# Experts in tiles of two blocks and of one, instead of two blocks throughout

**Profiler page.** The page is one execution under the profiler, slowest core; times in us unless marked ns, Lnnn a source line. Parts: engine busy times, 40 slices in busy tenths (PEclk is TensorE's granted clock), DMA queues, the critical chain, the costliest instruction groups (busy, mean ns, idle before and its releaser), DMA issues. The chain is left out here.

```text
span 3214.2 us, 36160 instructions
## 1 busy us (share of the span) xinstructions
PE 2630.9 (82%) x12152; PEld 1732.2 (54%) x12152; DVE 2440.5 (76%) x2295; ACT 1481.2 (46%) x2212; POOL 1057.8 (33%) x625
## 2 busy tenths in 40 slices
PE   5879889897988665699999459989889749999970
PEld 2334334343433222599999424444444339999970
DVE  1399999999999996677777467888877566777755
ACT  1554454445454331288888422131311018888850
POOL 0155555556555563422222311121000032222216
PEclk8999999899999887699999779999999859999995
DMA  3244456444545542377676511020101016767656
GB/s 107 60 132 142 129 142 151 125 146 127 149 129 141 146 130 82 112 241 236 229 234 231 173 55 46 19 73 8 58 0 39 13 64 224 233 233 232 238 162 189
DMA packets 285779, 432.28 MB, mean 134 GB/s; under 512 B 28592, under 2 KB 186544, under 8 KB 285696
## 3 DMA queue, kind: packets, MB, share of 16 engines
q1 hardware_dynamic: 250848, 373.60, 39.0%
q0 software_dynamic: 13632, 37.24, 3.4%
q10 hardware_dynamic: 21216, 20.45, 1.8%
HBM read 385.02 MB, written 46.20 MB: 134 GB/s over the span
## 5 line engine op out<-in xcount | busy, mean ns | idle before, releaser
L548 POOL TENSOR_TENSOR mam_w<-mam_w,mam_bc 128x1024 f32<-128x1024 f32 x256 | 601.1, 2348 | 587.2 <-DVE mam_wp L447 587.2
L574 PE MATMUL mam_yacc<-mam_w,keep_ident 128*128 128x512 f32 x1024 | 529.1, 643 | 146.3 <-POOL mam_w L548 132.9
L453 DVE TENSOR_TENSOR_SCAN mam_w<-mam_dA,mam_wp 128x1024 f32<-128x1024 f32 x256 | 585.5, 2287 | 38.1 <-ACT mam_dA L359 8.8
L1502 PE MATMUL mix_bank<-mix_prod,keep_ident 128*128 128x512 f32 x1024 | 465.9, 613 | 77.5 <-DVE mix_prod L1383 42.0
L1035 PE MATMUL ex_hp<-ex_xTs,ex_w1s 128*128 128x256 f32 x3744 | 461.7, 282 | 11.6 <-issue 7.8
L1035 PEld LDWEIGHTS ex_hp<-ex_xTs,ex_w1s 128*128 128x128 f32 x3744 | 453.8, 191 | 12.8 <-issue 8.2
L1035 PE MATMUL ex_yp<-ex_w2s,ex_hids 128*128 128x256 f32 x3744 | 458.7, 282 | 0.7 <-DVE ex_w2s L995 0.7
L1035 PEld LDWEIGHTS ex_yp<-ex_w2s,ex_hids 128*128 128x128 f32 x3744 | 444.8, 189 | 1.1 <-DVE ex_w2s L995 1.1
L574 PEld LDWEIGHTS mam_yacc<-mam_w,keep_ident 128*128 128x128 f32 x1024 | 191.1, 199 | 442.2 <-POOL mam_w L548 239.3
L925 POOL DMA_INDIRECT ex_xin<-s_h,keep_source x156 | 197.2, 1264 | 674.7 <-PE ex_tp L1045 645.2
L359 ACT ACTIVATE mam_dA<-mam_delta,mam_a_neg 128x511 f32<-128x511 f32 x512 | 332.8, 711 | 165.5 <-DVE mam_w L453 164.7
(11 more groups left out here) (220 smaller groups left out, 2671.2 us busy)
## 6 DMA issues: line engine op xcount, KB each, us to landing
ex_w<-in_w SPq DMA_DIRECT2D x156, 1024.0 KB, 6.0
mam_bc<-s_bc SPq DMA_DIRECT2D x256, 512.0 KB, 4.7
s_ybuf<-ex_y ACTq DMA_DIRECT2D x78, 256.0 KB, 3.9
ex_b<-in_b SPq DMA_DIRECT2D x78, 128.0 KB, 5.8
mam_x<-in_x SPq DMA_DIRECT2D x8, 512.0 KB, 6.4
mam_xres<-in_x SPq DMA_DIRECT2D x8, 512.0 KB, 7.5
mam_rep<-s_modrow SPq DMA_DIRECT2D x8, 512.0 KB, 8.2
s_x<-mam_x SPq DMA_DIRECT2D x8, 512.0 KB, 5.7
```

The costliest lines, as they stand in the source:

```text
L453: nc.vector.tensor_tensor_scan(w[q % 4][:, :, :].rearrange("p m t -> p (m t)"), dA[q % 4][:, :, :].rearrange("p m t -> p (m t)"), wp[:, :, ...
L548: nc.gpsimd.tensor_tensor(w[q % 4][:, :, :], w[q % 4][:, :, :], cn, ALU.mult).then_inc(hc_ok.sem, 1)
L574: ins = nc.tensor.matmul(yacc[:, m, :], ident[:, :], w[q % 4][:, m, :], start=fresh, stop=(q % NS == NS - 1))
L1502: mm = nc.tensor.matmul(bank[:, b0 + i, :], ident[:, :], prod[n % 4][:, 512 * i:512 * (i + 1)], start=a, stop=z)
```

**Old kernel.**

| | before |
|---|---|
| time, median of 3 (range) | 3216.71 us (3214.51 to 3226.32) |
| the profiled execution's time | 3216.36 us |
| its span | 3214.2 us |
| TensorE matmul busy | 2630.9 us (82%) |
| VectorE busy | 2440.5 us (76%) |
| ScalarE busy | 1481.2 us (46%) |
| GpSimd busy | 1057.8 us (33%) |
| 1400 to 1500 us (experts of layer 0): TensorE, VectorE, ScalarE busy | 100.00, 71.34, 82.68 us |
| 2800 to 2900 us (experts of layer 1): TensorE, VectorE, ScalarE busy | 100.00, 71.31, 81.19 us |
| 2600 to 2640 us (route of layer 1): TensorE, VectorE, GpSimd busy | 22.17, 34.56, 22.62 us |
| granted TensorE clock in these three stretches (1.00 is 2.4 GHz) | 1.00, 1.00, 0.54 |

**Task.**

```python
gates = softmax(xf @ Wg.T); topw, topi = top_k(gates, 2)      # layer 0: rows over the cap are dropped
h = gelu(einsum('ecd,edh->ech', buf, W1) + b1, approximate=False)   # 256 -> 1024
y = einsum('ech,ehd->ecd', h, W2) + b2                              # 1024 -> 256
out[t] = sum over k of topw[t, k] * y[expert(t, k), position(t, k)]  # a token's two rows
# layer 1: the same experts' form, weights divided by their sum, no cap
```

**Patch.** Each expert's rows are now rounded up to 128 (one block). There are 71 blocks instead of 78, in 32 tiles of two blocks (256 rows) and 7 of one (128 rows), still 39 tiles. Every fifth tile, from the fifth on, is a single. Within a single the up matmuls have 128 columns instead of 256 and the down product, the row gather, the Gelu, the splits and the store cover one block; weights and biases are loaded and split as before. Route computes counts, ends and places for pairs and for singles: ranks from an expert's last pair on jump to the place of its single. The loop's body holds ten tiles instead of two.

```diff
-NTILES = (K * T + E * (TS - 1)) // TS
-SLOTS = NTILES * TS
+BLOCKS = (K * T + E * (P - 1)) // P
+PAIRS = K * T // TS
+SINGLES = BLOCKS - 2 * PAIRS
+NTILES = PAIRS + SINGLES
+SLOTS = BLOCKS * P
+COLS = BLOCKS + BLOCKS % 2
+SINGLE = 4
...
-            link(V.tensor_scalar(cnt[:, :], inc[:, :, K * NT - 1], cap, None, ALU.min))
...
+            link(V.tensor_scalar(cnt2[:, 0, :], inc[:, :, K * NT - 1], cap, None, ALU.min))
+            link(V.tensor_scalar(cnt2[:, 1, :], inc[:, :, K * NT - 1], cap, float(P), ALU.min, ALU.subtract))
...
+            link(V.tensor_scalar(first[:, :], end[:, 1, E - 1:E], 2.0, 2.0 * PAIRS, ALU.mult, ALU.max))
+            lone_at, pair_at = base[:, 0, :], base[:, 1, :]
+            link(V.tensor_scalar(lone_at, lone_at, first[:, 0:1], None, ALU.add))
+            link(V.tensor_scalar(turn_at[:, :], lone_at, float(BLOCKS), -float(BLOCKS - 2 * PAIRS + 2), ALU.is_ge, ALU.mult))
+            link(V.tensor_tensor(lone_at, lone_at, turn_at[:, :], ALU.add))
+            link(V.tensor_tensor(jump[:, :], pair_at, pairs, ALU.add))
+            link(V.scalar_tensor_tensor(jump[:, :], jump[:, :], -2.0, lone_at, ALU.mult, ALU.add))
+            link(V.tensor_scalar(jump[:, :], jump[:, :], float(P), None, ALU.mult))
+            link(V.tensor_scalar(turn_at[:, :], pairs, float(TS), None, ALU.mult))
+            link(V.tensor_scalar(pair_at, pair_at, float(TS), None, ALU.mult))
...
-            link(V.tensor_tensor(tot[:, :, :], hotc, wide(base[:, :], K * NT), ALU.mult))
+            link(V.tensor_tensor(tot[:, :, :], rank[:, :, :], wide(turn_at[:, :], K * NT), ALU.is_ge))
+            link(V.tensor_tensor(tot[:, :, :], tot[:, :, :], wide(jump[:, :], K * NT), ALU.mult))
+            link(V.tensor_tensor(tot[:, :, :], tot[:, :, :], wide(pair_at, K * NT), ALU.add))
+            link(V.tensor_tensor(tot[:, :, :], tot[:, :, :], hotc, ALU.mult))
...
+        def tile(i, m):
+            lone, times = m % 5 == SINGLE, 2 if m % 5 == SINGLE else 8
+            idx = m // 5 if lone else 4 * (m // 5) + m % 5
+            count = (lambda per, k: k) if i is None else (lambda per, k: i * per + k)
+            return Tile(count(10, m), m % 2, count(5, m // 2), 1 if lone else SB, count(times, idx),
+                        count(times, PAIRS + idx if lone else idx), m, i)
...
         def tiles(eng, body):
...
-            with eng.Fori(1, (NTILES - 2) // 2) as i:
-                body(i * 2 + 1, 1, i)
-                body(i * 2 + 2, 0, i + 1)
...
+            with eng.Fori(0, (NTILES - 3) // 10) as i:
+                for m in range(3, 13):
+                    body(tile(i, m))
...
-                        mm = product(hp[i][:, m % 2, :], [(lambda s, k=k: w1s[par][:, s, k, m * P:(m + 1) * P],
-                                                           lambda s, k=k: xTs[par][:, s, k, :]) for k in range(KD)])
+                        mm = product(hp[i][:, m % 2, 0:P * t.blocks], [(lambda s, k=k: w1s[par][:, s, k, m * P:(m + 1) * P],
+                                                           lambda s, k=k: xTs[par][:, s, k, 0:P * t.blocks]) for k in range(KD)])
...
-                for s in range(SB):
+                for s in range(t.blocks):
                     mm = product(yp[par][:, s, :], [(lambda i, m=m: hids[par][:, i, m, s * P:(s + 1) * P],
                                                      lambda i, m=m: w2s[par][:, i, m, :]) for m in range(MH)])
```

More of the change, by code:

```diff
@@ L11 @@
+from collections import namedtuple
 from contextlib import ExitStack
@@ L43 @@
 UNITS = 2 * NS
+Tile = namedtuple("Tile", "n par rd blocks idx own m i")
 class Signal:
@@ L691, in route @@
         rank = r.sb("rank", [P, E, K * NT])
[L692 to L696, removed]
+        cnt2 = r.sb("cnt2", [P, 2, E])
+        cmp = r.sb("cmp", [P, 2, E, MAXT])
+        nt = r.sb("nt", [P, 2, E])
+        more = r.sb("more", [P, 2, E])
+        end = r.sb("end", [P, 2, E])
+        base = r.sb("base", [P, 2, E])
+        first = r.sb("first", [P, 1])
+        turn_at = r.sb("turn_at", [P, E])
+        jump = r.sb("jump", [P, E])
+        lone = r.sb("lone", [P, SINGLES])
+        own1 = r.sb("own1", [P, SINGLES, E])
+        own1f = r.sb("own1f", [P, SINGLES])
         own = r.sb("own", [P, NTILES, E])
@@ L717, in _ @@
             for c in by_pool:
-                nc.gpsimd.tensor_scalar(tile_id[:, c, :], iota[:, P:P + SLOTS // P], tile[:, c:c + 1], iota[:, 64 + c:65 + c],
+                nc.gpsimd.tensor_scalar(tile_id[:, c, :], iota[:, P:P + COLS], tile[:, c:c + 1], iota[:, 64 + c:65 + c],
                                         ALU.is_equal, ALU.mult).then_inc(ids_ok.sem, 1)
@@ new lines, in _ @@
+            link(V.tensor_reduce(nt[:, :, :], cmp[:, :, :, :], AX.X, ALU.add))
+            pairs, odd = nt[:, 1, :], nt[:, 0, :]
+            link(V.tensor_tensor(odd, odd, pairs, ALU.subtract))
+            link(V.memset(more[:, :, :], 1.0))
+            link(V.memset(more[:, :, 0:1], 0.0))
+            link(V.tensor_tensor_scan(end[:, :, :].rearrange("p a e -> p (a e)"), more[:, :, :].rearrange("p a e -> p (a e)"),
+                                      nt[:, :, :].rearrange("p a e -> p (a e)"), 0.0, ALU.mult, ALU.add))
@@ L799, in _ @@
+            link(V.tensor_tensor(jump[:, :], pair_at, pairs, ALU.add))
[3 more added lines that the diff above has]
+            link(V.tensor_scalar(pair_at, pair_at, float(TS), None, ALU.mult))
             tiles = iota[:, 24:24 + NTILES].unsqueeze(2).to_broadcast([P, NTILES, E])
-            link(V.tensor_tensor(own[:, :, :], end[:, :].unsqueeze(1).to_broadcast([P, NTILES, E]), tiles, ALU.is_le))
+            link(V.tensor_tensor(own[:, :, :], end[:, 1, :].unsqueeze(1).to_broadcast([P, NTILES, E]), tiles, ALU.is_le))
@@ L801, in _ @@
             link(V.tensor_reduce(ownf[:, :], own[:, :, :], AX.X, ALU.add))
+            link(V.tensor_scalar(lone[:, :], iota[:, P + 2 * PAIRS:P + BLOCKS], first[:, 0:1], None, ALU.subtract))
+            link(V.tensor_tensor(own1[:, :, :], end[:, 0, :].unsqueeze(1).to_broadcast([P, SINGLES, E]), wide(lone[:, :]), ALU.is_le))
+            link(V.tensor_reduce(own1f[:, :], own1[:, :, :], AX.X, ALU.add))
+            tail = ownf[:, PAIRS:]
+            link(V.scalar_tensor_tensor(tail, tail, float(E), tail, ALU.is_lt, ALU.mult))
@@ L802, in _ @@
+            link(V.tensor_tensor(tail, tail, own1f[:, :], ALU.add))
             link(V.tensor_scalar(keep["owner"][:, :], ownf[:, :], float(E - 1), None, ALU.min))
@@ L823, in _ @@
                 if c not in by_pool:
-                    V.tensor_scalar(tile_id[:, c, :], iota[:, P:P + SLOTS // P], tile[:, c:c + 1], iota[:, 64 + c:65 + c], ALU.is_equal, ALU.mult)
+                    V.tensor_scalar(tile_id[:, c, :], iota[:, P:P + COLS], tile[:, c:c + 1], iota[:, 64 + c:65 + c], ALU.is_equal, ALU.mult)
                 V.tensor_scalar(lane_hot[:, c, :], iota[:, P:2 * P], lane[:, c:c + 1], None, ALU.is_equal).then_inc(one_hot.sem, 1)
@@ L864, in experts @@
         W1, W2, B1, B2 = (io[f"{n}_{ly}"] for n in ("w1", "w2", "b1", "b2"))
-        ybuf = io[f"ybuf{ly}"].rearrange("(t s p) d -> t p s d", s=SB, p=P)
-        def one(ap, t):
-            return ap[t] if isinstance(t, int) else ap[bass.ds(t, 1)].rearrange("o p s d -> (o p) s d")
-        def tiles(eng, body):
-            for t in range(3):
-                body(t, t % 2, t // 2)
-            with eng.Fori(1, (NTILES - 2) // 2) as i:
-                body(i * 2 + 1, 1, i)
-                body(i * 2 + 2, 0, i + 1)
-            for t in range(1 + 2 * ((NTILES - 2) // 2), NTILES):
-                body(t, t % 2, t // 2)
+        pair_out = io[f"ybuf{ly}"][0:PAIRS * TS].rearrange("(t s p) d -> t p s d", s=SB, p=P)
@@ new lines, in after, with ahead, one, owner @@
+        def after(t):
+            return tile(t.i, t.m + 1)
+        def ahead(t):
+            return tile(t.i, t.m - 1)
+        def one(t):
+            out = lone_out if t.blocks == 1 else pair_out
+            return out[t.idx] if t.i is None else out[bass.ds(t.idx, 1)].rearrange("o p s d -> (o p) s d")
+        def owner(t):
+            return keep["owner"][0:1, t.own:t.own + 1] if t.i is None else keep["owner"][0:1, bass.ds(t.own, 1)]
+        def tiles(eng, body):
+            for m in range(3):
+                body(tile(None, m))
+            with eng.Fori(0, (NTILES - 3) // 10) as i:
+                for m in range(3, 13):
+                    body(tile(i, m))
+            for m in range(3 + 10 * ((NTILES - 3) // 10), NTILES):
+                body(tile(None, m))
@@ L880, in first, with body @@
         def first(t):
-            return isinstance(t, int) and t == 0
+            return t.i is None and t.m == 0
         def old(t):
-            return not isinstance(t, int) or t >= 2
+            return t.i is not None or t.m >= 2
         def final(t):
-            return isinstance(t, int) and t == NTILES - 1
+            return t.i is None and t.m == NTILES - 1
         @block.sync
         def _(sp):
```

(179 more changed lines are left out.)

24 lines of the change are left out of this document (12 added, 12 removed).

**Effect.** Run time stayed within half a per cent, up by 0.22%.

| | before | after |
|---|---|---|
| time, median of 20 (range) | 3219.61 us (3214.51 to 3226.32) | 3226.18 us (3218.94 to 3237.46) |
| ratio, 95% interval | | 1.0022 (1.0012 to 1.0031) |
| span of the profiled execution | 3214.2 us | 3217.1 us |
| route, first operation to the first gather: layer 0, layer 1 | 46.4, 46.0 us | 50.2, 50.4 us |
| experts, first gather to the end of the last matmul: layer 0, layer 1 | 476.6, 476.8 us | 476.7, 473.1 us |

The kernel became slower by 0.2%. The two lower rows are read from the times in the two traces. Route grew by 8.1 us over both layers; the experts, where a tenth of the row blocks went, gained only 3.5 us.

The account below looks back on a forecast made before the run. The prediction took TensorE to bound the experts' stages. Its sum was 3216.7 - 28 (singles) + 10 (route) + 2 (loop) = 3201 us, moved to 3198 for possibly column-bound up matmuls; range 3170 to 3216 us.

Parts of the forecast that it names:

- What bounds the stage: Experts' two stages: TensorE is the bound, 11.75 us per tile without gaps; 39 tiles per layer, weight loads and splits stay.
- The wait behind a single: Next up product waits for its rows' low half, ready 1.2 us early; about 1.2 of the down product's 2.95 us survive.
- the 28 us forecast: Gain at all single tiles, 2.0 us each: down product about 1.2, up product 0.7, transposes 0.1.
- The up product: In a single, 48 matmuls of 128 columns instead of 256, paced at 122 ns before: 0.7 us gained per single.
- the allowance in the forecast: Up matmuls of singles bound by columns, 61 ns each: about 30 us more gain, moving the likely time to 3198 us.
- The loop: Experts' loop body growing from two tiles to ten: 2 us added.
- Route: About 18 more operations in one serial chain, three of them wide at 0.69 us: 5 us per layer, 10 in all.
- The rival to the slow side: fp32r matmuls under 256 columns at quarter rate, 213 ns: 4.4 us lost per single, ending near 3255 us; slower given 0.08.

**Why the prediction was wrong.**

Forecast were 3198 us, a range of 3170 to 3216 us, and a chance of 0.57 for faster by over 0.5%; measured were 3226.18 us, 0.2% slower than before.

**The main cause.** The 14 single tiles do shorten TensorE's work, by 40 us of busy time (2630.9 to 2591.3 us, the slower stretches named below counted in), but the time ends where TensorE waits, and the change adds waits of about the same size. Behind every single TensorE stands idle for 1.8 to 2.3 us, 26.5 us in all, because the next rows' split comes at the end of a ScalarE and VectorE chain that the single did not shorten; at each of four jumps back in the ten-tile loop it stands idle for 2.6 to 3.2 us, 11.1 us; and in ten of these 18 places the granted clock then falls to its lower level, 1.2 GHz, for about 3 us, 1.6 us lost each time. Moving the split ahead of two Gelu groups, with nothing else changed, brought the changed kernel to 3190.15 us; writing the tiles out without a loop brought it to 3204.5 us; both together to 3160.63 us, 1.7% below the kernel before. With both edits, five tiles with one single among them take 54.76 us (1388.22 to 1442.98 us), where five pairs of the kernel before took 58.77 (1410.54 to 1469.31 us): a single is then worth 4.0 us, twice what was forecast.

**What bounds the stage: right.** TensorE does bound the experts' stage, and the tile count, the weight loads and the weights' splits stay as they were.

**The wait behind a single: seen and sized nearly right, but priced without its consequence.** The forecast said that about 1.2 us of the down product's 2.95 us would survive, because the rows' low half is ready 1.2 us before TensorE asks for it. The trace shows a wait of mostly 1.86 us, so about 0.9 us survive: from the start of the down product to the next up product TensorE takes 4.86 us (1465.04 to 1469.90) instead of 5.73. What was missing is the clock. In seven of 14 cases the up product behind the wait ran for about 3 us at a granted clock of 0.50 and took 7.45 instead of 5.82 us. A single with the clock kept saves 1.94 us over its four tiles (45.06 us from 1436.68 to 1481.74 us, where four pairs take 47.00), the 2.0 us that were forecast; one with the clock lost saves nothing to 0.6 us (47.06 us from 1377.86 to 1424.92 us). So the 28 us forecast were some 16. That the 1.94 us meet the 2.0 is partly luck: the down product gave 0.9 us (1.2 were forecast), the up product 0.36 (0.7), the transposes 0.2 (0.1), and the remaining 0.5 came from products beside the single that ran at the faster of two paces (5.61 instead of 5.82 us), which the forecast did not have.

**The up product: its size was half of what was taken.** The forecast took 0.7 us per single; the product fell from 5.83 to 5.47 us, 0.36 us. Half the columns buy 6% because a matmul of 128 columns still starts only 111 ns after the one before it ((5.47 - 0.27) / 47). The Trainium skill, "TensorE: Matmul & The Clock Gate", section "LDWEIGHTS (loading the stationary operand)", gives a load's time as its columns over 1.2, an estimate of 107 ns for 128; the trace's pace agrees with a stream that is held by its weight loads. At 111 ns a matmul the allowance in the forecast that columns alone could bound it (61 ns, 30 us more gain, 3 us in the likely time) was wrong.

**The loop: the step that failed outright.** The forecast added 2 us for a body of ten tiles instead of two. In the trace the four jumps cost 11.1 us of waiting and three products at the lower clock, 16 us together. The kernel before with a ten-tile body and nothing else changed took 3238.64 us against 3219.15, ratio 1.0062; the changed kernel without the loop was 15 us (spans) to 22 us (medians) faster than with it. The short body had 16 jumps back per layer and none of these waits. The kernel without a loop fetched 1.41 MB of code, with the long loop 1.54 MB, and only the latter waited. At each of the four jumps the code queue moves a packet as the wait begins, and during the short loop it moves none, though the trace does not name the engine that a packet is for. The Trainium skill, "Runtime: NRT & Kernel Launch", section "Instruction fetch mechanics", says that code is prefetched strictly in sequence and that a taken branch to a page not held stalls until it is fetched; the waits at the long body's jumps, and their absence in straight code and in the short loop, agree with it.

**Route: right.** 10 us were forecast for both layers; by the traces it grew by 3.8 and 4.4 us, 8.1 us.

**The rival to the slow side: it did not happen.** An fp32r matmul at a quarter of the rate below 256 columns would have cost 213 ns; the up matmuls of 128 columns take 114 ns. The kernel became slower for other reasons than this. The 3255 us given for it do not follow from the forecast's own terms either: a single that loses 4.4 us and gains 1.3 makes 3216.7 + 12 + 14 x 3.1, about 3272 us.

The sum with measured terms: 16 us gained at the singles, 16 us lost at the jumps, 8 us lost in route, 8 us slower; the medians say 6.6 us. The two traces differ by only 2.9 us of span: beside these terms the first two tiles of both layers took 1.8 us less, and what lies outside route and the experts 1.7 us less. So the sum holds to a few microseconds and no closer.

**What to carry to other kernels.**

Work taken from the bounding engine is gained only as far as the other engines' chains reach ahead of it: look for the operation that is ready last before each product, and how long before. If its slack is less than what is taken away, move it forward in the same change. A longer loop body is not free: where the bounding engine has no slack, compare the jump of a long body with straight code, and count for every wait on TensorE the stretch at the lower clock that may follow.

**What the runs showed of the hardware.**

- The same wait of TensorE, 1.86 to 1.88 us, was followed by a granted clock of 0.50 in some cases and by 1.00 in others: products of 48 matmuls took 7.44 to 7.45 us or 5.92 us. In the run with the rows split earlier and no loop, where the longest wait behind a single was 0.69 us, no product behind one was slow.
- At a granted clock of 1.00 the same 48 up matmuls run at one of two paces, 5.61 or 5.82 us, often for several tiles in a row; the faster pace shows in 24 products of the changed kernel and in 4 of the kernel before. Why was not tried.
- Halving the columns of an fp32r matmul from 256 to 128 shortens 48 of them from 5.83 to 5.47 us only.
